# Fused attention weights, two contexts and two normalised groups made one block earlier

## The edit

The second attention's object is split: its constructor now runs ahead of the first block and makes the tiles and semaphores that the early work needs, and `place` makes the others in the second block. The four fusing steps take their bank as an argument and are called at k = 36 and k = 40 of the mixture, in the bank that the quantised weights had used. The first two contexts are loaded at the end of the first block's transfers. GpSimd normalises the first two groups in the first block, where VectorE did it in the second. To find room, the quantised part's `w1q` and `w2q` use a tile of the first attention that is free by then.

```diff
@@ OneHead: fusing @@
-    def fuse_tensor(self, pe):
+    def fuse_tensor(self, pe, ps):
         w = self.w
-        pe.matmul(self.ps_s[:, 0], w["hw"], w["qw_t"], start=True, stop=True)
-        pe.matmul(self.ps_s[:, 1], w["cw"], w["kw_t"], start=True, stop=True)
-        pe.matmul(self.ps_s[:, 2], w["vw_t"], w["cw"], start=True, stop=True)
+        pe.matmul(ps[:, 0], w["hw"], w["qw_t"], start=True, stop=True)
+        pe.matmul(ps[:, 1], w["cw"], w["kw_t"], start=True, stop=True)
+        pe.matmul(ps[:, 2], w["vw_t"], w["cw"], start=True, stop=True)
         for i, (second, first) in enumerate((("q", "h"), ("k", "c"), ("v", "c"))):
-            last = pe.matmul(self.ps_s[:, 3, i:i + 1], w[second + "w_t"], w[first + "b"], start=True, stop=True)
+            last = pe.matmul(ps[:, 3, i:i + 1], w[second + "w_t"], w[first + "b"], start=True, stop=True)
         last.then_inc(self.fused_step, 1)
...
+    def fuse_again(self, pe, ps):
         w = self.w
         pe.wait_ge(self.fused_step, 2)
...
+        pe.matmul(ps[:, 0], self.made[:, 2], w["ow_t"], start=True, stop=True)
+        pe.matmul(ps[:, 1], self.made_b[:, 2:3].to_broadcast([D, T]), w["ow_t"], start=True, stop=False)
+        pe.matmul(ps[:, 1], w["ob"].to_broadcast([D, T]), self.g["ident"], start=False, stop=True)\
           .then_inc(self.fused_step, 1)
...
+    def fuse_scalar(self, act, ps):
         act.wait_ge(self.fused_step, 1)
-        act.activation(self.made[:], self.ps_s[:, 0:3], ACT.Copy)
+        act.activation(self.made[:], ps[:, 0:3], ACT.Copy)
         for i, name in enumerate(("qb", "kb", "vb")):
...
         last.then_inc(self.fused_step, 1)
+
+    def fuse_scalar_again(self, act, ps):
         act.wait_ge(self.fused_step, 3)
...
+        act.activation(self.vo_w[:], ps[:, 0], ACT.Copy)
+        act.activation(self.vo_bias[:], ps[:, 1], ACT.Copy).then_inc(self.fused_step, 1)
@@ OneHead.tensor @@
-            if n == 0:
-                self.fuse_again(pe)
@@ Quantised @@
-        self.w1q, self.w2q = sb("w1q", [128, FT, D]), sb("w2q", [D, self.F])
...
+    def borrow(self, pair):
+        self.w1q, self.w2q = pair[:, 0], pair[:, 1].rearrange("p f d -> p (f d)")
@@ one_head_and_quantised @@
-                for n in range(GROUPS):
+                for n in range(2, GROUPS):
                     a1.context(sp, n)
...
-                a1.normalise(dve, 0)
-                a1.normalise(dve, 1)
...
-                a1.fuse_scalar(act)
...
-                a1.fuse_tensor(pe)
@@ opening @@
+        m1.borrow(a0.probs[0])
...
                 m0.sync(sp)
+                a1.context(sp, 0)
+                a1.context(sp, 1)
...
                     m0.expert_scalar(act, k)
+                    if k == 36:
+                        a1.fuse_scalar(act, ps_w)
+                    if k == 40:
+                        a1.fuse_scalar_again(act, ps_w)
...
-                for first in (0, 2, 4):
+                after.invert(pool, 0, 2)
+                a1.normalise(pool, 0)
+                a1.normalise(pool, 1)
+                for first in (2, 4):
                     after.invert(pool, first, first + 2)
...
                         m1.weights_tensor(pe, WEIGHTS_AT[k], ps_w)
+                    if k == 36:
+                        pe.wait_ge(m1.w_taken, 2)
+                        a1.fuse_tensor(pe, ps_w)
+                    if k == 40:
+                        a1.fuse_again(pe, ps_w)
```

More of the change, by code:

```diff
@@ L739, with __init__ @@
     LAST = GROUPS + 4
-    def __init__(self, nc, ctx, tag, g, banks, x, norm, tg, ctx_t, w, scale, after):
+    def __init__(self, nc, ctx, tag, g, x, norm, ctx_t, w):
         def sb(name, shape, dt=F32):
@@ L748, in __init__, with place, sb, sem @@
         R = range(2)
-        self.g, self.x, self.norm, self.tg, self.ctx_t, self.w, self.scale_by, self.after = g, x, norm, tg, ctx_t, w, scale, after
+        self.nc, self.tag, self.g, self.x, self.norm, self.ctx_t, self.w = nc, tag, g, x, norm, ctx_t, w
         self.rows = [sb(f"rows{i}", [T, GB, D]) for i in R]
+        self.cs = [sb(f"cs{i}", [D, GB, T]) for i in R]
+        self.made, self.vo_w, self.vo_bias = sb("made", [D, 3, D]), sb("vo_w", [D, D]), sb("vo_bias", [T, D])
+        self.made_b = sb("made_b", [D, 3])
+        self.fused_step = sem("fused_step")
+        self.ctx_in = [sem(f"ctx_in{i}") for i in R]
+        self.rows_ready, self.turned, self.v_made = sem("rows_ready"), sem("turned"), sem("v_made")
+    def place(self, ctx, banks, tg, scale, after):
+        def sb(name, shape, dt=F32):
+            return ctx.enter_context(self.nc.sbuf_tensor(f"{self.tag}_{name}", shape, dt))
+        def sem(name):
+            return ctx.enter_context(self.nc.semaphore(f"{self.tag}_{name}"))
+        R = range(2)
+        self.tg, self.scale_by, self.after = tg, scale, after
         self.xs = [sb(f"xs{i}", [D, GB, T]) for i in R]
-        self.cs = [sb(f"cs{i}", [D, GB, T]) for i in R]
         self.q_t = [sb(f"q_t{i}", [D, GB, T]) for i in range(3)]
@@ L761, in __init__ @@
         self.probs_t = [sb(f"probs_t{i}", [T, GB, T]) for i in R]
-        self.made, self.vo_w, self.vo_bias = sb("made", [D, 3, D]), sb("vo_w", [D, D]), sb("vo_bias", [T, D])
-        self.made_b = sb("made_b", [D, 3])
         self.ps_x, self.ps_q, self.ps_k, self.ps_v, self.ps_s, self.ps_t, self.ps_y = (
             b.rearrange("p (j t) -> p j t", j=GB) for b in banks[0:7])
[L767 to L770, removed]
+        self.xs_ready, self.q_made, self.k_made = sem("xs_ready"), sem("q_made"), sem("k_made")
         self.q_ready, self.k_ready, self.v_ready = sem("q_ready"), sem("k_ready"), sem("v_ready")
@@ L785, in fuse_tensor @@
         for i, (second, first) in enumerate((("q", "h"), ("k", "c"), ("v", "c"))):
-            last = pe.matmul(self.ps_s[:, 3, i:i + 1], w[second + "w_t"], w[first + "b"], start=True, stop=True)
+            last = pe.matmul(ps[:, 3, i:i + 1], w[second + "w_t"], w[first + "b"], start=True, stop=True)
         last.then_inc(self.fused_step, 1)
-    def fuse_again(self, pe):
+    def fuse_again(self, pe, ps):
         w = self.w
         pe.wait_ge(self.fused_step, 2)
-        pe.matmul(self.ps_t[:, 0], self.made[:, 2], w["ow_t"], start=True, stop=True)
-        pe.matmul(self.ps_t[:, 1], self.made_b[:, 2:3].to_broadcast([D, T]), w["ow_t"], start=True, stop=False)
-        pe.matmul(self.ps_t[:, 1], w["ob"].to_broadcast([D, T]), self.g["ident"], start=False, stop=True)\
+        pe.matmul(ps[:, 0], self.made[:, 2], w["ow_t"], start=True, stop=True)
+        pe.matmul(ps[:, 1], self.made_b[:, 2:3].to_broadcast([D, T]), w["ow_t"], start=True, stop=False)
+        pe.matmul(ps[:, 1], w["ob"].to_broadcast([D, T]), self.g["ident"], start=False, stop=True)\
@@ L795, in fuse_again @@
           .then_inc(self.fused_step, 1)
-    def fuse_scalar(self, act):
+    def fuse_scalar(self, act, ps):
         act.wait_ge(self.fused_step, 1)
-        act.activation(self.made[:], self.ps_s[:, 0:3], ACT.Copy)
+        act.activation(self.made[:], ps[:, 0:3], ACT.Copy)
         for i, name in enumerate(("qb", "kb", "vb")):
-            last = act.activation(self.made_b[:, i:i + 1], self.ps_s[:, 3, i:i + 1], ACT.Identity, bias=self.w[name])
+            last = act.activation(self.made_b[:, i:i + 1], ps[:, 3, i:i + 1], ACT.Identity, bias=self.w[name])
@@ L802, in fuse_scalar @@
         last.then_inc(self.fused_step, 1)
+    def fuse_scalar_again(self, act, ps):
         act.wait_ge(self.fused_step, 3)
-        act.activation(self.vo_w[:], self.ps_t[:, 0], ACT.Copy)
-        act.activation(self.vo_bias[:], self.ps_t[:, 1], ACT.Copy).then_inc(self.fused_step, 1)
+        act.activation(self.vo_w[:], ps[:, 0], ACT.Copy)
+        act.activation(self.vo_bias[:], ps[:, 1], ACT.Copy).then_inc(self.fused_step, 1)
     def context(self, sp, n):
@@ L985, in weights_vector @@
         if i == 6:
-            dve.tensor_scalar(self.w2q[:], w2, self.s_w_inv[:, FT:5], M, ALU.mult, ALU.add).then_inc(self.w_step, 1)
+            dve.tensor_scalar(self.w2q, w2, self.s_w_inv[:, FT:5], M, ALU.mult, ALU.add).then_inc(self.w_step, 1)
             dve.wait_ge(self.w_step, 9)
-            dve.tensor_scalar(self.w1q[:], self.w1q[:], M, -128.0, ALU.subtract, ALU.max).then_inc(self.w_step, 1)
+            dve.tensor_scalar(self.w1q, self.w1q, M, -128.0, ALU.subtract, ALU.max).then_inc(self.w_step, 1)
         if i == 7:
-            dve.tensor_scalar(self.w2q[:], self.w2q[:], M, -128.0, ALU.subtract, ALU.max).then_inc(self.w_step, 1)
+            dve.tensor_scalar(self.w2q, self.w2q, M, -128.0, ALU.subtract, ALU.max).then_inc(self.w_step, 1)
             dve.wait_ge(self.w_step, 11)
-            dve.tensor_scalar(self.w1q[:], self.w1q[:], 127.0, None, ALU.min)
-            dve.tensor_scalar(self.w2q[:], self.w2q[:], 127.0, None, ALU.min).then_inc(self.w_step, 1)
+            dve.tensor_scalar(self.w1q, self.w1q, 127.0, None, ALU.min)
+            dve.tensor_scalar(self.w2q, self.w2q, 127.0, None, ALU.min).then_inc(self.w_step, 1)
```

(11 more changed lines are left out.)

## The computation

```python
# L0_ffn, on 32 x 128 rows of 128
scores = sigmoid(l2norm(x) @ l2norm(gate_w).T)       # 16 experts, the best 8
g, u = einsum('nd,edh->neh', x, w_gate), einsum('nd,edh->neh', x, w_up)
y = einsum('neh,ehd->ned', silu(g) * u, w_down)      # plus a shared expert
# L1_xattn, one head
h = x @ hW.T + hb ; c = ctx @ cW.T + cb
q = h @ qW.T + qb ; k = c @ kW.T + kb ; v = c @ vW.T + vb
attn = softmax(q @ k.T / sqrt(128))
out = (attn @ v + q) @ oW.T + ob
# x = x + tanh(g) * layer(layernorm(x))
```

## Where the time went without the edit

| | before |
|---|---|
| median of 3 runs | 874.72 us |
| lowest, highest | 873.63, 879.66 us |
| profiled execution, its time | 872.51 us |
| its span | 870.7 us |
| TensorE busy | 726.1 us (83%) |
| VectorE busy | 585.1 us (67%) |
| ScalarE busy | 405.4 us (47%) |
| GpSimd busy | 368.8 us (42%) |
| mean granted TensorE clock | 0.922 |

### Its profile

The page is one execution under the profiler, slowest core; times in us unless marked ns, Lnnn a source line. Parts: engine busy times, 40 slices in busy tenths (PEclk is TensorE's granted clock), DMA queues, the critical chain, the costliest instruction groups (busy, mean ns, idle before and its releaser), DMA issues. The chain is left out here.

```text
span 870.7 us, 20852 instructions
## 1 busy us (share of the span) xinstructions
PE 726.1 (83%) x7956; PEld 499.9 (57%) x7959; DVE 585.1 (67%) x1484; ACT 405.4 (47%) x730; POOL 368.8 (42%) x847
## 2 busy tenths in 40 slices
PE   3499899998999999997995663569999997778774
PEld 1266676765666666666784132346777674566653
DVE  3577677865677766663587976247887773677863
ACT  3256677663222222222762264347667763444431
POOL 4676565752001010102562016286557464566630
PEclk9999999999999999997997577559999998999996
DMA  5657643305444444311100000334444400010100
GB/s 147 187 162 220 179 143 130 93 4 114 85 97 98 99 99 90 75 33 36 38 25 0 0 1 24 121 123 148 149 145 135 138 26 1 13 38 25 50 25 24
DMA packets 67779, 72.72 MB, mean 84 GB/s; under 512 B 5008, under 2 KB 54880, under 8 KB 67424
## 3 DMA queue, kind: packets, MB, share of 16 engines
q1 hardware_dynamic: 66960, 67.43, 28.1%
q10 hardware_dynamic: 720, 3.95, 1.3%
HBM read 56.42 MB, written 14.94 MB: 82 GB/s over the span
## 5 line engine op out<-in xcount | busy, mean ns | idle before, releaser
L82 POOL TENSOR_SCALAR n_eps_var<-n_mv 128x4 f32<-128x4 f32 (+2 forms) x29 | 8.7, 299 | 233.0 <-DVE n_mv L73 219.5
L302 DVE TENSOR_REDUCE a_rowmax<-a_ps_s 128x8 f32<-128x1024 f32 x64 | 78.2, 1222 | 25.8 <-PE a_ps_s L404 24.4
L302 DVE TENSOR_REDUCE a_rowmax<-ps_s 128x8 f32<-128x1024 f32 x64 | 78.1, 1220 | 24.2 <-PE ps_s L404 23.3
L662 ACT ACTIVATE m_silu<-ps_s 128x512 f32<-128x512 f32 x64 | 38.2, 597 | 117.0 <-PE ps_e L700 115.5
L344 ACT ACTIVATE a_probs<-a_ps_e 128x1024 f32<-128x1024 f32 x64 | 65.6, 1024 | 28.1 <-PE a_ps_e L422 24.7
L344 ACT ACTIVATE a_probs<-ps_e 128x1024 f32<-128x1024 f32 x64 | 65.6, 1025 | 28.0 <-PE ps_e L422 24.8
L623 DVE TENSOR_TENSOR m_prod<-m_silu,ps_e 128x512 f32<-128x512 f32 x64 | 43.8, 684 | 49.0 <-ACT m_silu L662 49.0
L699 PE MATMUL ps_s<-m_xs,wp 128*128 128x512 f32 x128 | 66.2, 599 | 0.0
L700 PE MATMUL ps_e<-m_xs,wp 128*128 128x512 f32 x128 | 65.4, 592 | 0.0
L628 DVE TENSOR_TENSOR m_hid<-m_prod,a_parts_t 128x512 f32<-128x512 f32 x64 | 44.3, 693 | 7.0
L275 POOL TENSOR_TENSOR a_negmax<-a_zeros,a_rowmax 128x16 bf16<-128x16 f32 x64 | 14.2, 222 | 79.0 <-DVE a_rowmax L302 79.0
(11 more groups left out here) (381 smaller groups left out, 1929.7 us busy)
## 6 DMA issues: line engine op xcount, KB each, us to landing
a_parts_t<-scratch SPq DMA_DIRECT2D x192, 128.0 KB, 3.0
a_parts_t<-combine SPq DMA_DIRECT2D x16, 768.0 KB, 10.2
scratch<-a_k_parts SPq DMA_DIRECT2D x16, 384.0 KB, 2.6
scratch<-a_q_parts SPq DMA_DIRECT2D x16, 384.0 KB, 3.1
a_ctx_b<-ctx_t SPq DMA_DIRECT2D x16, 256.0 KB, 3.3
a_parts_t<-combine SPq DMA_DIRECT2D x16, 256.0 KB, 4.2
x<-x_in SPq DMA_DIRECT2D x8, 256.0 KB, 4.1
a_cs<-ctx_t SPq DMA_DIRECT2D x8, 256.0 KB, 2.7
```

What stands on the lines that cost most here:

```text
L302: dve.tensor_reduce(self.rowmax[n % self.BUFS][:, :, 4 * half:4 * half + 4], self.ps_s, AX.X, ALU.max).then_inc(self.max_ready, 1)
L662: act.activation(self.silu[k % 2][:], self.ps_g[k % 2], ACT.Silu).then_inc(self.silu_ready, 1)
```

## A guess before measuring

TensorE was taken as the limit in the mixture, and its order of work as filling the head's pipeline. 4.1 us removed less 1.5 given back leaves 2.6; with 2.0 added, 0.6 us faster: 874.0 us, range 871 to 877.

## Measured

Change in run time: -0.53%.

The changed kernel takes 871.49 us (median of 11 executions, 867.87 to 874.87), the kernel before 876.68 us (11 executions, 872.36 to 879.66). The ratio is 0.9947, with a 95% interval of 0.9922 to 0.9973: 4.6 us faster, between 2.4 and 6.8 (the two medians alone lie 5.2 us apart). Measured a second time it was 0.996 (0.9931 to 0.9988), 3.5 us faster, between 1.1 and 6.0. One execution of the kernel before, at 1379.58 us, and one of the kernel before with filler matmuls further down, at 1199.65 us, are over a third longer than all others and are left out of the ratios.

What follows compares the result with a forecast made beforehand.

Steps and rivals of the forecast that it cites:

- TensorE is the limit in the mixture, and nine matmuls cost 2.0 us there at full clock: In the mixture: six wide and three one-column matmuls, 0.22 us each, add 2.0 us on the limiting engine.
- ScalarE's copies fell into idle time: In the mixture: ScalarE's seven small copies were to fall into its idle time.
- 4.1 us come off the head: Second block's head: first fusing, 2.55 us, and second fusing between transposes and keys, 1.52 us, leave TensorE's order of work.
- About 1.5 us are given back: Second block's head: if the clock's rise stays near 410.1, query projection and first scores fall before it, losing some 1.5 us.
- VectorE's normalising and the contexts bring little alone: Second block's head: normalising two groups and two context loads ran beside TensorE's fusing, so removing them alone brings little.
- The sum: Whole kernel: 2.0 us added in the mixture, 2.6 us removed at the head, 0.6 us faster, 874.0 us.

## Review

### Why the time fell inside the range although one step of the sum failed

The main cause of the outcome: nine fusing matmuls left the head of the second block (from its start to its first attention scores), where TensorE's order of work is the path and most of it ran at half clock, for the mixture, where they run at full clock. The head fell from 10.28 to 5.57 us, the mixture grew from 188.8 to 190.9 us: 2.6 us net by the traces, 4.6 us (2.4 to 6.8) by the timed runs. With everything else changed and the same matmuls done once more at the head, the keys started 3.85 us later (4.72 us after the block's start, not 0.87), the head was 8.83 us long and the kernel no faster than the one before (0.9992, 0.9959 to 1.0025). So the 4.7 us are 3.85 us of matmuls, 0.44 us of waits for ScalarE's copies and for the fused weights, and 0.4 us that the values took less. What pays is the clock: the matmuls that took 3.85 us at the head take 2.1 us in the mixture.

- *TensorE is the limit in the mixture, and nine matmuls cost 2.0 us there at full clock.* Right: 1.26 + 0.67 us in the timeline, 2.1 us in the length of the mixture. ScalarE's copies fell into idle time, as forecast; it still waited 0.88 us for TensorE behind them. They are six, where seven were counted, which changes nothing.
- *4.1 us come off the head.* Right: 2.55 us of first fusing, and 1.74 us between the start of the transposes and that of the keys (2.61 before, 0.87 after), 4.3 us in all. The forecast had 1.52 for the second, since it took the modelled duration of the transposes where the start of one to the start of the next was to be taken.
- *About 1.5 us are given back, if the clock rises 8.3 us after TensorE's first work in the block, whatever that work is.* This is the step that failed. In the changed kernel the head saw 3.2 us at half clock, in its repeat 3.4 us, and nothing was given back: the values came to the queries 0.4 us sooner (1.19 us instead of 1.60). The head's saving was 4.7 us, not 2.6 us. The delay of the rise isn't a constant that one trace gives: 8.4 us of half clock with the fusing at the head in the kernel before, 5.8 us with the very same matmuls in the kernel that did them a second time, 3.4 us in the kernel before with filler matmuls ahead of the block. The Trainium skill, "TensorE: Matmul & The Clock Gate", section "Part 1: The HAM clock gate", says that the gate's timing isn't tied to the kernel's start and that the same kernel can show different numbers of slow matmuls from run to run. The trace agrees in part: the changed kernel had nearly the same length of half clock in its two traces, 3.2 and 3.4 us, but the clock fell ahead of the block's start in the first (mean 0.97 in the idle stretch) and behind it in the second (1.00).
- *VectorE's normalising and the contexts bring little alone.* Right for them alone: with only these early the keys came 5.17 us after the block's start, against 5.16 us. But they are a condition of the gain: with only the fusing early the head was 9.15 us, the keys starting only after 3.46 us, behind the rows and the context's load, and the kernel was no faster (0.9995, 0.9963 to 1.0026).
- *The sum: 2.6 us removed, 2.0 us added, 0.6 us faster, too little to see; 874.0 us.* By the traces it is 4.7 less 2.1, 2.6 us, and by the timed runs 4.6 us, which eleven executions on each side tell from zero. The time forecast lay 2.5 us above the measured 871.49 us, and that this is inside 871 to 877 us is in part luck: the forecast started from the 874.72 us of three executions, and the median of all eleven of the kernel before is 876.68 us, so 2.0 us of the missing gain were in the starting point.

What stays open: the gains by the timed runs are 0.6 to 2.0 us larger than those by mixture and head in the traces, in all seven kernels. Six of them share two sets of runs of the kernel before, so a common error of that side is possible; it isn't settled. The interval of the whole change, 2.4 to 6.8 us, holds the 2.6 us of the traces. Also open is what sets the length of the half clock: nothing here tells why the same matmuls had 8.4 us of it in one kernel and 5.8 us in another.

### What to carry to other kernels

A setup of matmuls at the head of a stage costs the stage's clock, not the engine's best: here 0.43 us for a 128-column matmul at half clock against 0.22 us in the dense stage before, so moving it pays even when that stage has TensorE as its limit and not a gap to give. Without the half clock there is little to win by it: 5.2 us less at half clock hold, by an estimate, up to 2.6 us of the 4.7 us that the head lost, and the mixture took 2.1 us back. Move everything that the first real product waits for, or the next wait takes the place of the one removed: the rows (1.2 us) and the load (3.5 us) had been hidden behind 4.3 us of setup. And don't carry the delay of the clock's rise from one trace into a sum; take it as a range: in the heads here the half clock held for 3.2 to 8.5 us behind an idle stretch of 3.3 us ahead of the block, and for 3.4 us or not at all behind one of 1.4 us.

### What the runs showed of the hardware that was not expected

The half clock can begin within the idleness or after it. TensorE's idle stretch ahead of the block was 3.31 or 3.32 us in every kernel without filler; the mean clock in it was 0.72 in the kernel before, which fell to half 1.5 us after TensorE's last product, 0.97 in the changed one, and 1.00 in its repeat and in the kernel with only the fusing early, which fell to half only when the new block had begun. With 1.38 us of idleness the whole change kept full clock throughout its head.

The half clock can also hold on through nearly dense work: in the head of the kernel before it held for 8.4 of 10.28 us, while TensorE was busy for 9.42 us of them.

The spread of the kernel's times goes in part with that of the clock. Over the eleven executions of the changed kernel the fastest, 867.87 us, had a mean granted clock of 0.929 and the slowest, 874.87 us, one of 0.920; but 868.85 us had 0.923 and 871.68 us had 0.926. The profiled repeat, at 879.49 us and 0.916, has nearly the same head as the first trace (5.68 us against 5.57); it had started the gated activations at 211.9 us instead of 207.6, with the first attention, which the change doesn't touch, at a mean clock of 0.98 instead of 0.99. A single trace of each kernel can thus be off by more than the whole effect looked for, and the stages have to be compared one by one.
